# A second copy of the rounded queries, one head behind the other, and one buffer for the first layout

### What does this kernel compute?

```python
B, S, D = (2, 512, 1024)
H, KVH, HD = (32, 8, 128)
LAT, LH = (256, 32)
q = (x @ w_q).reshape(bsz, q_len, H, HD).transpose(0, 2, 1, 3)
k = (x @ w_k).reshape(bsz, q_len, KVH, HD).transpose(0, 2, 1, 3)
v = (x @ w_v).reshape(bsz, q_len, KVH, HD).transpose(0, 2, 1, 3)
lq = x @ w_lq
lk = (lq @ w_lk).reshape(bsz, q_len, LH, HD).transpose(0, 2, 1, 3)
lv = (x @ w_lv).reshape(bsz, q_len, LH, HD).transpose(0, 2, 1, 3)
q, k, lk = rope(q), rope(k), rope(lk)
k = jnp.repeat(k, GROUPS, axis=1)
v = jnp.repeat(v, GROUPS, axis=1)
attn = _causal_attn(q, k, v, SCALE)
lat = _causal_attn(q, lk, lv, SCALE)
return attn @ w_o + lat @ w_lo   # both laid out as rows of all heads
...
```

### What does the change do?

The rounded queries qT_hi, [row, head], are kept in one buffer instead of two that alternate by period. In the room of the second buffer lies q_heads, [head, row]: ScalarE copies qT_hi into it once per period, in the other order, at the end of the period (in the first stage right after qT_hi). The latent units (4 to 7) take the high part of their queries from q_heads; units 0 to 3 still read qT_hi. The low part, qT_lo, keeps its two buffers and its layout and is used by both. qT_hi now waits for the scores of units 0 to 3 of the period before, q_heads for all scores of the period before, and the first latent unit of a period for q_heads.

In FIRST, `first_q_heads` follows `first_qT_hi`, and `q_heads` is the last word of FIRST and of MIDDLE (after `next_key_hi1 next_key_lo1`). The rest of the diff:

```diff
@@ -324,7 +324,8 @@
         lk_at = place[0]
         lk_hi, lk_lo = (sb(n, [P, HG, S], F32R) for n in ("lk_hi", "lk_lo"))
         qT_at = place[0]
-        qT_hi, qT_lo = (sb(n, [P, 2, P, HG], F32R) for n in ("qT_hi", "qT_lo"))
+        qT_hi, q_heads = sb("qT_hi", [P, P, HG], F32R), sb("q_heads", [P, HG, P], F32R)
+        qT_lo = sb("qT_lo", [P, 2, P, HG], F32R)
         turned_at = place[0]
         turned, turn = (sb(n, [P, 2, S], F32) for n in ("turned", "turn"))
         zeros = sb("zeros", [P, S], F16, turned_at)
@@ -391,6 +392,7 @@
         v_ready, v_done = sem("v_ready"), sem("v_done")
         q_ready, q_read, q_roped = sem("q_ready"), sem("q_read"), sem("q_roped")
         qT_ready, qT_hi_done, qT_lo_done = sem("qT_ready"), sem("qT_hi_done"), sem("qT_lo_done")
+        q_heads_done = sem("q_heads_done")
         scores_ready, masked, exped = sem("scores_ready"), sem("masked"), sem("exped")
         inverted, scaled = sem("inverted"), sem("scaled")
         pT_ready, pT_hi_done, pT_lo_done = sem("pT_ready"), sem("pT_hi_done"), sem("pT_lo_done")
@@ -605,8 +607,19 @@
                 if name == "qT_hi":
                     g = a[0]
                     act.wait_ge(qT_ready, g + 1)
-                    nc.scalar.activation(qT_hi[:, g % 2], heads_last(BANK[VALUES if g else 0]),
+                    if g:
+
+                        act.wait_ge(scores_ready, UNITS * (g - 1) + HG)
+                    nc.scalar.activation(qT_hi[:], heads_last(BANK[VALUES if g else 0]),
                                          ACT.Copy).then_inc(qT_hi_done, 1)
+                if name == "q_heads":
+                    g = a[0]
+                    act.wait_ge(qT_hi_done, g + 1)
+                    if g:
+
+                        act.wait_ge(scores_ready, UNITS * g)
+                    nc.scalar.activation(q_heads[:], qT_hi[:].bitcast(F32).rearrange("p n h -> p h n"),
+                                         ACT.Copy).then_inc(q_heads_done, 1)
                 if name == "exp":
                     s = a[0]
                     act.wait_ge(masked, s + 1)
@@ -812,7 +825,7 @@
                     g = a[0]
                     dve.wait_ge(qT_hi_done, g + 1)
                     nc.vector.tensor_tensor(qT_lo[:, g % 2], heads_last(BANK[VALUES if g else 0]),
-                                            qT_hi[:, g % 2].bitcast(F32),
+                                            qT_hi[:].bitcast(F32),
                                             ALU.subtract).then_inc(qT_lo_done, 1)
                 if name == "mask":
                     s = a[0]
@@ -1126,10 +1139,12 @@
                     n = keys_of(s)
                     if u < HG:
                         at = SUB * TILE_OF[u]
-                        queries = [t[:, g % 2, at:at + SUB].rearrange("p n h -> p (n h)") for t in (qT_hi, qT_lo)]
+                        queries = [t[:, at:at + SUB].rearrange("p n h -> p (n h)") for t in (qT_hi, qT_lo[:, g % 2])]
                         keys = [t[:, g, 0:n] for t in (k_hi, k_lo)]
                     else:
-                        queries = [t[:, g % 2, :, u - HG] for t in (qT_hi, qT_lo)]
+                        if u == HG:
+                            pe.wait_ge(q_heads_done, g + 1)
+                        queries = [q_heads[:, u - HG], qT_lo[:, g % 2, :, u - HG]]
                         keys = [t[:, u - HG] for t in (lk_hi, lk_lo)]
                     product(BANK[SCORES][:, 0:n], queries, keys, True, True).then_inc(scores_ready, 1)
                 if name == "pT":
```

More of the change, by code:

```diff
@@ L168, in step_of @@
         return name[6:], 0
-    if name in ("q", "q_rope", "qT", "qT_hi", "qT_lo", "next_lk", "next_rope", "next_key_hi", "next_key_lo"):
+    if name in ("q", "q_rope", "qT", "qT_hi", "qT_lo", "q_heads", "next_lk", "next_rope", "next_key_hi", "next_key_lo"):
         if g + 1 >= KVH:
```

### What does the profiler show before the change?

One profiled execution on the slowest core, in us unless ns is written; L12 is line 12 of the kernel. 1 busy time (PEld: TensorE's weight loads), 2 busy tenths in 40 slices (PEclk: granted clock), 3 DMA queues, 4 the chain that ended last, 5 costly groups with the idle time before them and its releaser, 6 DMA issues.

```text
span 576.2 us, 8939 instructions; the slowest of 8 cores (573.2 to 576.2 us)
## 1 busy us (share of the span) xinstructions
PE 560.7 (97%) x3053; PEld 480.6 (83%) x3053; DVE 395.7 (69%) x714; ACT 323.2 (56%) x628; POOL 350.2 (61%) x251
## 2 busy tenths in 40 slices
PE   7999999999999999999999999999999999979996
PEld 4888887878998899888989898998898888859855
DVE  3327657898736764784577867766777798984686
ACT  4534355655754664566368655754675568757430
POOL 1457697673664685569256946693687467897200
PEclk8999999999999999999999999999999999999999
DMA  8955446673364466646558667676668865246100
GB/s 195 236 153 153 135 126 168 184 226 122 115 207 146 130 169 187 180 128 186 186 159 258 175 190 197 237 213 188 182 191 225 276 193 165 92 147 201 57 1 38
DMA packets 50301, 96.74 MB, mean 168 GB/s; under 512 B 5712, under 2 KB 6352, under 8 KB 49744
## 3 DMA queue, kind: packets, MB, share of 16 engines
q1 hardware_dynamic: 50256, 96.17, 57.5%
HBM read 95.62 MB, written 0.52 MB: 167 GB/s over the span
## 4 chain that ended last, share of the span: by engine, by line
PE 83%; DVE 8%; POOL 3%; issue 3%; ACT 1%; DMA 1%; SPq 0%; DVEq 0%; ACTq 0%
PE bank L994 19%; PE bank L996 19%; PE bank L995 19%; PE bank L1194 9%; PE bank L1147 3%; PE bank L1047 3%; PE bank L1164 3%; POOL w_lo L552 2%; PE bank L1183 2%; PE bank L1256 2%; PE bank L1051 1%; DMA w_raw<-weights 1%; DVE wf_lo L898 1%; DVE probs L835 1%; PE bank L1239 1%
## 5 line engine op out<-in xcount | busy, mean ns | idle before, releaser
L552 POOL TENSOR_TENSOR w_lo<-w_raw,w_hi 128x512 fp32r<-128x512 f32 x200 | 275.0, 1393 | 165.8 <-ACT w_hi L585 165.0
L585 ACT ACTIVATE w_hi<-w_raw 128x512 fp32r<-128x512 f32 (+1 forms) x245 | 148.1, 624 | 83.5 <-PE bank L996 58.9
L994 PE MATMUL bank<-pT_hi,xr_hi 128*128 128x512 f32 (+2 forms) x192 | 68.2, 355 | 0.0
L1194 PEld LDWEIGHTS bank<-y,w_lv 128*128 128x128 f32 x512 | 64.3, 191 | 3.2
L1194 PE MATMUL bank<-y,w_lv 128*128 128x128 f32 x512 | 65.8, 275 | 0.0
L996 PE MATMUL bank<-pT_hi,xr_lo 128*128 128x512 f32 (+2 forms) x192 | 65.2, 340 | 0.0
L995 PE MATMUL bank<-pT_lo,xr_hi 128*128 128x512 f32 (+2 forms) x192 | 64.7, 337 | 0.0
L798 DVE TENSOR_TENSOR w_lo<-w_raw,w_hi 128x512 fp32r<-128x512 f32 (+1 forms) x45 | 48.9, 1101 | 22.0 <-ACT w_hi L585 22.0
L558 POOL TENSOR_TENSOR lk_lo<-turned,lk_hi 128x512 fp32r<-128x512 f32 x32 | 45.5, 1429 | 22.7 <-ACT lk_hi L598 22.7
L644 ACT ACTIVATE y<-bank 128x512 f32<-128x512 f32 x64 | 37.8, 591 | 23.8 <-PE bank L1183 23.8
L614 ACT ACTIVATE probs<-probs,row_min 128x512 f32<-128x512 f32 (+1 forms) x64 | 40.6, 634 | 16.4 <-DVE row_min L825 16.4
(11 more groups left out here) (191 smaller groups left out, 1316.7 us busy)
## 6 DMA issues: line engine op xcount, KB each, us to landing
w_raw<-weights SPq DMA_DIRECT2D x243, 256.0 KB, 3.4
w_lv<-lv_weights SPq DMA_DIRECT2D x64, 256.0 KB, 3.8
w_raw<-xs SPq DMA_DIRECT2D x16, 256.0 KB, 3.9
ctx_sb<-ctx_rows SPq DMA_DIRECT2D x4, 1024.0 KB, 9.0
wf_sb<-ffn_weights SPq DMA_DIRECT2D x8, 512.0 KB, 5.3
xr_last<-x_last SPq DMA_DIRECT2D x1, 512.0 KB, 4.7
x_own<-x_rows SPq DMA_DIRECT2D x1, 512.0 KB, 5.4
out<-y_sb SPq DMA_DIRECT2D x2, 256.0 KB, 2.2
```

The costliest lines, as they stand in the source:

```text
L552: nc.gpsimd.tensor_tensor(w_lo[:, s], w_raw[:, n % RAW], w_hi[:, s].bitcast(F32), ALU.subtract).then_inc(lo_pool, 1)
L585: nc.scalar.activation(dest[:, 0:w], w_raw[:, n % RAW, 0:w], ACT.Copy).then_inc(hi_done, 1)
L994: nc.tensor.matmul(dst, still[0], move[0], start=start, stop=False)
L1194: last = nc.tensor.matmul(BANK[LATENT][:, P * h:P * (h + 1)], w_lv[:, i % LV, HD * h:HD * (h + 1)], y[:, c % Y_SLOTS, h], start=c == 0 and ...
```

### What were the times without the change?

| | |
|---|---|
| time, median of 3 runs | 596.83 us (577.9 to 608.5) |
| the profiled execution's own time | 578.01 us |
| its span on the profiled (slowest) core | 576.2 us |
| spans of the 8 cores | 573.2 to 576.2 us |
| TensorE matmul busy | 560.7 us (97%) |
| TensorE weight load busy | 480.6 us (83%) |
| VectorE busy | 395.7 us (69%) |
| GpSimd busy | 350.2 us (61%) |
| ScalarE busy | 323.2 us (56%) |
| share of TensorE in the chain that ended last | 83% |

### Faster or slower?

The edit hardly moved the run time (+0.17%).

The change made the kernel very slightly slower: the ratio to the kernel before is 1.0017, with a 95% interval of 1.001 to 1.0025, which is about 1.0 us (medians 578.02 and 577.02 us of 22 executions each). That is inside the 2% band, and outside what noise explains. In some executions, two of the three behind the 596.83 us given ahead of the prediction and nearly all of the first set of experiments, cores of the chip ran at a lower clock: the ratios of the change and of the second set leave such executions out, the two ratios given for the first set compare such executions with such and say little by themselves, and shifts are taken from undisturbed cores alone.

The account below looks back on a forecast made before the run. The prediction took TensorE, 97% busy, to bound the kernel. Packed loads at -0.6 us and late weight splits at +0.5 us summed to about nothing on 578.0: 577.8 us predicted, range 573 to 600.

Parts of the forecast that it names:

- the 2% band: Whole kernel: time within 2% of before, chance 0.95; faster by over 2% 0.02, slower 0.03.
- TensorE bounds the kernel: Whole kernel: TensorE is 97% busy and 83% of the chain of waits.
- a term counts only if it moves a matmul's start: TensorE around the change: matmuls issue back to back, so a term counts only by moving a start or making TensorE wait.
- long loads are hidden under 512-column matmuls: Latent products: matmuls pace at about 0.23 us with either load; of 7.7 us load time, 0.6 us shows.
- a copy costs what the first layout's does: ScalarE: eight added copies of about 0.6 us each, 4.7 us in all.
- late weight splits: TensorE's waits for GpSimd's low parts of the weights, which hang on ScalarE: perhaps 0.5 us added to 2.1 us.
- the first layout's single buffer: The single buffer's new wait is for scores finished long before: 0.
- idle time in front of the copy's place: Period end: ScalarE has just waited 3.20 us for VectorE where the copies sit.
- Its sign for the small difference: Whole kernel: 577.8 us predicted against 578.0 before, very slightly faster.
- strongest way to the other side: All eight copies reach TensorE through late weight splits: 582.7 us, still no 2%.

Follow-up runs that it names:

- the first set of experiments: Changed kernel with copies moved, or long loads (ratio 1.0003), or a shorter copy (no ratio); kernel before with high-part latent loads packed, no copy (0.999).
- the second set: Changed kernel with both kinds of copies moved, run again: ratio 0.9989 to the kernel before; with only the period-end copies moved: 0.9998.

### Why was the prediction wrong?

The main cause of the outcome: the probabilities of the first period's last unit are ready for TensorE 1.0 us later, since ScalarE's new copy stands right ahead of their rounding, and TensorE, which had 0.13 us to spare there, loses 1.0 us. The first copy, ahead of a split of x, costs another 0.5 us in the same way. The packed weight loads give back 0.5 us. Together it is +0.9 to +1.0 us by the matmuls' shifts, and the measured ratio is 1.0017, about +1.0 us. With both kinds of copies moved to where ScalarE has room, nothing else changed, the ratio was 0.9989 (0.9975 to 1.0003) and both delays were gone.

- The prediction said that TensorE bounds the kernel and that a term counts only if it moves a matmul's start. That held, and it is how the cause was found.
- It said that long loads are hidden under 512-column matmuls and that of 7.7 us of load time some 0.6 us would show. With the loads packed and no copy made, 0.5 to 0.6 us showed. The size was about right, in part by luck, since the reason was only half of it: the covered loads bring somewhat less than 0.01 us each, and there are four products whose load nothing covers. Each of the four gains 0.12 to 0.14 us, and two lose it at once in the waits behind them.
- It said that a copy costs what the first layout's does, 0.6 us. It took 1.11 us. The first layout's copy reads PSUM, this one reads every fourth 32-bit element of SBUF; read in order, the same copy took 0.62 us. The Trainium skill, page "Advanced Engine Details and Errata", section "SBUF Cachelines", says that SBUF is read in lines of 16 bytes and that an access to another line each time is penalized; four elements of 32 bits are 16 bytes, and the trace agrees: 1.11 against 0.62 us for ScalarE, 309 against 188 ns for a weight load.
- The step that failed in the sum is the one that gave the copies 0.5 us by way of late weight splits (GpSimd's low parts of the weights, which need ScalarE's rounded ones first), and the first layout's single buffer nothing. The buffer cost nothing, but neither did the splits: TensorE's 2.1 us of waits for the low parts of the weights stayed 2.1 us. The cost came by another way, and it was 1.5 us in place of 0.5. The prediction argued from idle time in front of the copy's place (ScalarE had waited 3.20 us for VectorE at a later period's end). That idle time ends with the arrival of the very data that ScalarE then hurries on; it gives a copy behind it no room. What counts is what stands behind the copy and who waits for it: here ScalarE's rounded probabilities, then VectorE's low part of them, then TensorE's product, with 0.13 us to spare at the first period's end, and at a later one still 0.48 us left with the copy in place. The prediction looked at one later period, and the two costly places lie in the first period, at its start and at its end.
- The forecast of no change over 2% and the range of 573 to 600 us held the time, 578.02 us. Its sign for the small difference, 577.8 on 578.0, did not.
- Its strongest way to the other side, all copies passed on whole through late splits (582.7 us), did not happen: six of the eight copies made TensorE wait nowhere, and its matmuls gained as much in those periods as with no copy made (0.5 us).

### What carries over to other kernels?

When work is added to an engine off the critical path, don't ask how long that engine idled before the place, ask what stands next in its queue and how much time the engine waiting for that has in hand; check it in the first and the last period too, where the room can be another (here 0.13 us without the copy, against some 1.5). A copy that spares another engine a stride pays the stride itself, on its own clock. A shortened weight load is worth its whole time only where nothing covers it and no wait follows (two places here, 0.25 us); under a long matmul each of them brought less than 0.01 us.

### What did the runs show of the hardware?

- A weight load of 128 columns with every fourth 32-bit element took 309 ns, a packed one 188 ns, yet in 28 of 32 products 512-column matmuls started 0.22 to 0.24 us apart with either, since loads overlap them. In the four products whose first load was not covered (three behind matmuls of 128 columns, one load that started 0.28 us late) it was 0.43 to 0.45 us with the long load and 0.30 to 0.32 with the packed one.
- ScalarE's copy of 128x512 took 0.62 us from packed SBUF, 1.11 us from SBUF with a stride of four elements, and 0.59 us from PSUM in an order whose neighbours lie 128 elements apart. Only the SBUF stride cost.
- A stop of TensorE costs more than its wait: 0.79 us of wait moved the following matmuls by 1.02 us, and 0.24 us by 0.5 us.
- VectorE's sum of two SBUF operands beside GpSimd. In the changed kernel one in each of five later periods took 1.69 us in place of 0.69 us. GpSimd and VectorE, profile after:

```profile
304.20 3.81 POOL L554 TENSOR_TENSOR w_lo<-w_raw,w_hi 128x512 fp32r<-128x512 f32 x3 [1.32 <-ACT w_hi L587]
```

```profile
306.86 1.69 DVE L769 TENSOR_TENSOR turned<-turned,turn 128x512 f32<-128x512 f32 x1
```

The sum starts while GpSimd's three subtractions still run and ends 0.54 us after they end (308.01). The same in the kernel before:

```profile
303.31 3.80 POOL L552 TENSOR_TENSOR w_lo<-w_raw,w_hi 128x512 fp32r<-128x512 f32 x3 [0.30 <-ACT w_hi L585]
```

```profile
306.99 0.69 DVE L756 TENSOR_TENSOR turned<-turned,turn 128x512 f32<-128x512 f32 x1
```

There the three end at 307.11, 0.12 us after the sum starts: the new copy delays ScalarE's w_hi, and so the subtractions, by about 1 us. The Trainium skill, page "SBUF — State Buffer", section "SBUF: two separate sides", says that the port pair which the two engines share is locked for a whole instruction, by GpSimd or by a VectorE operation with two SBUF inputs, and that the other blocks; the trace agrees, by its 1.69 us. The five make 5.0 of the 6.3 us by which VectorE's busy time rose (395.7 to 402.0 us), and cost TensorE nothing that shows: with the copies moved elsewhere these long sums were gone, and the matmuls gained the same 0.5 us from 150 us on.
